# Attention in fp32: three buffers of probabilities, and another order of peak and score matmuls on TensorE

## What was changed

The probabilities get three buffers in place of two, and ScalarE's wait is for the `weigh` of three key tiles back in place of two. In steps 3 and 4 of a quarter each peak is computed ahead of its half of the scores, no longer behind it. In step 2 of a turn's last quarter, the turning of the maxima stands behind the first half of the scores, no longer ahead of it.

```diff
+    PROBS = 3
-        probs = sb("t_p", [P, 2, S])
+        probs = sb("t_p", [P, PROBS, S])
...
-                        if hf == 0:
-                            act.wait_ge(pv_done, n * KT + kt + 1)
-                        nc.scalar.activation(probs[:, kt % 2, hf * 1024:(hf + 1) * 1024].rearrange("p (j n) -> p j n", n=512),
+                        if hf == 0 and n * KT + kt >= PROBS:
+                            act.wait_ge(pv_done, n * KT + kt - PROBS + 3)
+                        nc.scalar.activation(probs[:, (n * KT + kt) % PROBS, hf * 1024:(hf + 1) * 1024].rearrange("p (j n) -> p j n", n=512),
...
-                        mm = nc.tensor.matmul(pv_ps[j * VW:(j + 1) * VW, :], v[:, u, kt, :], probs[:, kt % 2, j * 512:(j + 1) * 512],
+                        mm = nc.tensor.matmul(pv_ps[j * VW:(j + 1) * VW, :], v[:, u, kt, :], probs[:, (n * KT + kt) % PROBS, j * 512:(j + 1) * 512],
...
                         weigh(n, u, ahead, 4 * j)
+                        next_scores(2, 0)
                         if last and ahead >= 1:
                             turn_maxima(n + 1, (u + 1) % SLOTS, (n + 2) * QUADS, there)
-                        next_scores(2, 0)
                         peak_at(3)
                         next_scores(2, 1)
                         if last and there:
                             pe.wait_ge(nT_ready, n + 2)
                         peak_at(4)
                         weigh(n, u, ahead, 4 * j + 1)
-                        next_scores(3, 0)
-                        peak_at(5)
-                        next_scores(3, 1)
-                        peak_at(6)
-                        weigh(n, u, ahead, 4 * j + 2)
-                        next_scores(4, 0)
-                        peak_at(7)
-                        next_scores(4, 1)
-                        peak_at(8)
-                        weigh(n, u, ahead, 4 * j + 3)
+                        for step, r in ((3, 5), (4, 7)):
+                            peak_at(r)
+                            next_scores(step, 0)
+                            peak_at(r + 1)
+                            next_scores(step, 1)
+                            weigh(n, u, ahead, 4 * j + step - 1)
```

## The computation

```python
qkv = (x @ Wqkv).reshape(b, l, 3, H, DH)              # b = 2, l = 2048, H = 16, DH = 16
q, k, v = (qkv[:, :, 0], qkv[:, :, 1], qkv[:, :, 2])
q = q * cos + rotate_half(q) * sin
k = k * cos + rotate_half(k) * sin
scores = jnp.einsum('bqhd,bkhd->bhqk', q, k) * scale
attn = jax.nn.softmax(scores, axis=-1)
out = jnp.einsum('bhqk,bkhd->bqhd', attn, v)
```

## Where the time went without the edit

| | before |
|---|---|
| time, median of 3 | 2777.82 us (2777.65 to 2779.14) |
| the profiled execution's own time | 2786.16 us |
| its span | 2784.3 us |
| TensorE matmul busy | 2365.4 us (85%) |
| VectorE busy | 1947.6 us (70%) |
| ScalarE busy | 1507.8 us (54%) |
| 1200 to 1300 us (attention): TensorE, VectorE, ScalarE busy | 94.00, 86.99, 87.98 us |
| granted TensorE clock in these 100 us | 1.00 |

### One profiled run, no edit

The page is one execution under the profiler, slowest core; times in us unless marked ns, Lnnn a source line. Parts: engine busy times, 40 slices in busy tenths (PEclk is TensorE's granted clock), DMA queues, the critical chain, the costliest instruction groups (busy, mean ns, idle before and its releaser), DMA issues. The chain is left out here.

```text
span 2784.3 us, 38616 instructions
## 1 busy us (share of the span) xinstructions
PE 2365.4 (85%) x12378; PEld 1217.4 (44%) x12379; DVE 1947.6 (70%) x4510; ACT 1507.8 (54%) x1980; POOL 471.0 (17%) x468
## 2 busy tenths in 40 slices
PE   6968599999946647999999999999999999678886
PEld 2558566666634422333333333333333333255554
DVE  4647633333328857888888878888888885388895
ACT  1113211111112222888888878888888889454552
POOL 0013121111143210000000000000000000177775
PEclk8975579999979875999999989999999999788898
DMA  5136301111143343133323313323331330277775
GB/s 175 68 112 216 107 27 45 45 43 45 43 109 106 136 135 51 32 59 61 52 39 60 61 31 60 61 43 49 60 57 38 57 60 25 73 222 220 240 209 172
DMA packets 126093, 243.85 MB, mean 88 GB/s; under 512 B 28902, under 2 KB 69350, under 8 KB 119562
## 3 DMA queue, kind: packets, MB, share of 16 engines
q1 hardware_dynamic: 88682, 147.77, 23.2%
q0 software_dynamic: 27056, 85.09, 10.5%
q10 hardware_dynamic: 10224, 9.31, 1.0%
HBM read 187.67 MB, written 53.37 MB: 87 GB/s over the span
## 5 line engine op out<-in xcount | busy, mean ns | idle before, releaser
L1571 DVE TENSOR_REDUCE t_peak<-t_mx_ps 128x2 f32<-128x1024 f32 (+1 forms) x896 | 936.5, 1069 | 196.7 <-PE t_mx_ps L1668 186.0
L1631 ACT ACTIVATE t_p<-t_sT_ps 128x1024 f32<-128x1024 f32 x1024 | 992.0, 1022 | 132.5 <-PE t_sT_ps L1693 132.4
L1668 PE MATMUL t_mx_ps<-t_k,t_q 48*128 48x512 f32 x1792 | 506.1, 444 | 87.1 <-DVE t_peak L1571 87.1
L1704 PE MATMUL t_pv_ps<-t_p,t_v 128*32 128x512 f32 x4096 | 549.8, 609 | 0.7 <-ACT t_p L1631 0.6
L1693 PE MATMUL t_sT_ps<-t_q,t_k 50*128 50x512 f32 x2048 | 489.0, 443 | 14.4 <-DMA t_q<-t_negT 10.0
L1693 PEld LDWEIGHTS t_sT_ps<-t_q,t_k 50*128 50x128 f32 x2048 | 206.3, 186 | 354.5 <-ACT t_p L1631 280.6
L1668 PEld LDWEIGHTS t_mx_ps<-t_k,t_q 48*128 48x128 f32 x1792 | 221.9, 190 | 304.3 <-DVE t_peak L1571 233.2
L1868 POOL DMA_INDIRECT p_Y<-in_L_table_dram,p_sl x256 | 258.8, 1011 | 232.7 <-DVE p_sl L1953 156.3
L1540 POOL COPY t_v<-v 128x256 f32<-128x256 f32 x32 | 12.7, 400 | 1219.5 <-PE t_pv_ps L1704 1219.5
L1035 DVE TENSOR_TENSOR e_fuse<-e_u_ps,e_silu 128x512 f32<-128x512 f32 x71 | 49.1, 692 | 207.0 <-PE e_u_ps L969 207.0
L1639 ACT ACTIVATE t_gain<-t_sT_ps 128x1024 f32<-128x1024 f32 x128 | 131.0, 1023 | 102.0 <-PE t_sT_ps L1668 102.0
(11 more groups left out here) (220 smaller groups left out, 2674.0 us busy)
## 6 DMA issues: line engine op xcount, KB each, us to landing
t_q<-qk_dram SPq DMA_DIRECT2D x192, 128.0 KB, 4.9
t_k<-qk_dram SPq DMA_DIRECT2D x192, 128.0 KB, 7.7
qk_dram<-c_parts SPq DMA_DIRECT2D x32, 512.0 KB, 3.9
ys_dram<-e_y ACTq DMA_DIRECT2D x71, 128.0 KB, 1.7
od_dram<-t_o SPq DMA_DIRECT2D x128, 64.0 KB
od<-od_dram SPq DMA_DIRECT2D x16, 512.0 KB, 6.3
t_kd<-kd_dram SPq DMA_DIRECT2D x192, 32.0 KB, 7.7
x_res<-in_L_attn_x_dram SPq DMA_DIRECT2D x1, 4096.0 KB, 20.9
```

The source lines that it names most:

```text
L1571: nc.vector.reduce_max(peak[:, w, at:at + count], mx_ps[:, 0:2, :] if count == 2 else mx_ps[:, 2:3, :], AX.X).then_inc(mx_read, 1)
L1631: nc.scalar.activation(probs[:, kt % 2, hf * 1024:(hf + 1) * 1024].rearrange("p (j n) -> p j n", n=512), sT_ps[:, slot], ACT.Exp).then_inc ...
L1668: return nc.tensor.matmul(to, q[half:half + ROWS, u, m * P:(m + 1) * P], keys[half:half + ROWS, u], start=True, stop=True)
L1704: mm = nc.tensor.matmul(pv_ps[j * VW:(j + 1) * VW, :], v[:, u, kt, :], probs[:, kt % 2, j * 512:(j + 1) * 512], start=(kt == 0), stop=(kt ...
```

## Timing with the edit

About level: a run takes 0.34% more time than it did.

The changed kernel takes 2789.68 us, median of 6 runs, against 2778.48 us of 6 runs of the kernel before; the medians are 11.2 us apart. The ratio over all of these runs is 1.0034, with a 95% interval from 1.0018 to 1.0050. It is slower by about a third of a per cent.

What follows compares the result with a forecast made beforehand. TensorE's in-order stream was taken to set the pace. A sum of 0 per quarter plus 0 to 8 us, likeliest about 2, over 31 turns gave 2780 us, range 2770 to 2789.

Steps and rivals of the forecast that it cites:

- What bounds: In steps 2 to 4 TensorE's in-order stream sets the pace; ScalarE has the gap, 0.18 us waiting for scores.
- The third buffer frees nothing: Each key tile's scores stand in TensorE's order behind the weighing the old wait asked for; ScalarE already waited for something later.
- No change in a plain quarter: Steps 3 and 4: score halves about 0.24 us later, into slack; third peak still waits for VectorE; sum per quarter 0.
- its risk: Step 3's first peak waits on VectorE's pair read: a tenth of a us in 128 quarters, 13 us, 2791 us; slower: 0.28.
- The turning of the maxima, once a turn: DMA rows about 0.25 us later, a peak fills 0.24 us; net 0 to 0.25 us in 31 turns, likeliest about 2 us.

## Looking back

### Why the prediction was right or wrong

The main cause of the slower time is the one line that puts the turning of the maxima (one transposing matmul in each turn) behind the first half of the scores in step 2 of the turn's last quarter. With that line alone moved, the kernel took 2791.52 us, 0.38% more than before, and a turn (one head, about 40 us) took 40.35 us instead of 39.93; 31 turns make 13 us of it. The change as a whole costs 0.37 us a turn, 11.5 us, since its other part, the order in steps 3 and 4, gives back a little.

In what follows a weighing is the eight matmuls of one key tile's probabilities with the values. Scores and peaks come as pairs of matmuls, one on each half of the array's height; some peaks are a single matmul with a PSUM bank of its own, which VectorE must have read before the next one writes it.

**What bounds: right.** The prediction took TensorE's program order for the pace, with ScalarE waiting for it. In all kernels the losses and gains that were traced are waits and gaps in that order.

**The third buffer frees nothing: right.** With it alone the kernel took 2779.22 us, ratio 0.9995 (0.9985 to 1.0004). In the program the scores of a key tile stand in TensorE's order behind the weighing that the old wait asked for, so that wait can't end last.

**No change in a plain quarter: nearly right.** The prediction let the third peak of a quarter wait for VectorE as before, and put the sum at 0. That peak does start 1.82 us after the first, before and after, so an earlier end on VectorE brings nothing. The prediction let each half of the scores come later by 0.24 us (half of the 0.58 us that it read between two halves is 0.29); the first half of a step came 0.34 us later and the second 0.24, and it cost nothing. But step 3 grew from 2.13 to 2.19 us. The prediction named such a wait as its risk and looked at the wrong bank: the pair was read in time, the single bank was not. With the single-bank peak of step 3 one pair later, step 3 of the changed kernel took 2.13 us again, and a turn 40.13 instead of 40.30 us. In three quarters of a turn this is 0.15 to 0.2 us. The 2791 us that the prediction set for its risk lie near the measured time by luck: most of the loss came once a turn and not from step 3.

**The turning of the maxima, once a turn: here the step failed.** The prediction let only the DMA rows with the turned maxima come later, by about 0.25 us, had a peak fill 0.24 us of the scores' wait for them, and set the net at 0 to 0.25 us, with 2 us in all as likeliest. It read that wait, 0.51 us, in one of the longer turns in the middle of the stage (40.29 us); in most turns, which take 39.93 us, it is 0.19 us. Three things were left out or mis-sized:

- It shifted a matmul's place and took its cost as unchanged. The turning uses the whole height of the array, scores and peaks use its halves. Behind a weighing it cost 0.21 us, the step to the next matmul. Between two pairs, TensorE needed 0.43 us to come to it, 0.21 us to leave it, and the pair behind it took 0.34 us to the next instead of 0.24: 0.99 + 0.43 + 0.21 + 0.34 us from the weighing to the second half of the scores against 0.99 + 0.21 + 0.34 + 0.24 us before, 0.19 us more. The Trainium skill, in "TensorEngine Tiling (Array Packing)", section "Key Properties", says that changing the tiling mode drains TensorE; the trace agrees, with 0.43 us from the pair to the turning where the next pair would have come after 0.34. The last turning of the stage, with no peaks beside it, shows the same 0.43 us, so this part doesn't hang on the bank of the next point:

```profile
2346.55 0.50 PE L1694 MATMUL t_sT_ps<-t_q,t_k 50*128 50x512 f32 x2
2346.98 0.28 PE L1714 MATMUL t_mx_ps<-ident,t_neg 128*16 128x128 f32 x1
```

- It followed the turned maxima to the DMA only. They lie in the bank that the single-bank peak of step 2 writes, so this peak waits until VectorE has copied them out. Before, it came just in time; after, it started 0.42 us behind the scores instead of 0.24, and the weighing 0.43 us behind it instead of 0.36: 0.25 us more. This 0.25 us and the 0.19 us above make up the 0.44 us from one weighing to the next (2.38 to 2.82 us). The split between them is read from the trace; no run took one of them away alone.
- The wait for the rows absorbs the delay only if a peak stands ahead of the scores that need them. With the turning moved alone, these scores came 1.19 us behind the weighing ahead of them, as before, since the rows came later by as much as TensorE did. In the full change they no longer wait, which gives back about 0.19 us. Net, the last quarter went from 10.31 to 10.58 us, just beyond the upper end of the prediction's 0 to 0.25.

**The order in steps 3 and 4** taken alone is no loss: 2776.62 us, ratio 0.9984 (0.9974 to 0.9994), a turn 39.87 us. It loses 0.06 us in step 3 of a plain quarter and wins the 0.19 us wait for the rows.

The forecast of 2780 us, with 0.50 for no clear change and 0.28 for slower, was thus too low by the terms of the turning and the single bank: 0.27 us and about 0.14 us in the turn read here. The measured 2789.68 us lie 0.7 us above the upper end of the stated range, 2789 us.

### What to carry to other kernels

Where an in-order engine sets the pace, a move by one place is costed at every instruction that waits for the moved one's result, also through a shared bank, and not only at the consumer one has in mind. A matmul that uses another shape of the array is best placed where the shape changes anyway: in this kernel the turning cost 0.21 us behind a weighing and 0.40 us between two pairs. And a buffer added on a wait that never ended last brings nothing: compare the wait with what stands ahead of the consumer in program order before spending the memory.

### What the runs showed of the hardware that was not expected

From the start of a weighing TensorE comes to the next matmul after 0.99 to 1.00 us where nothing has to be waited for, and from the first pair to the second in 0.34 us, while pairs among themselves follow every 0.23 to 0.24 us, whatever mix of scores and peaks they are. The extra tenth of a microsecond appears again behind the turning (0.34 us), though that matmul itself streams only 128 columns.

The lower clock came right behind a wait of TensorE. Three of the six profiled executions hold such a stretch, and in each the clock fell less than 1 us after the end of a wait for the DMA rows: 1.73 us in the kernel before, 1.79 us with three buffers alone, 1.32 us with the single-bank peak of step 3 one pair later. That the wait is the cause is not shown. These three executions took 7 to 9 us more than the medians of their kernels (2778.48, 2779.22 and 2784.71 us), against 11.2 us for the whole change, so the spans of two single profiles can't be compared here.
